# Projecting v inside the attention stage instead of beside q and k

## What was changed

The v units leave the projections, which keep q and k alone (33 units with the one for the window). In the attention stage TensorE projects v two tiles ahead of its use into the PSUM half that the second score buffer had; ScalarE takes the tanh, VectorE multiplies (silu as z times 1 + tanh(z/2), its factor taken into the later scale), and the queue of SyncE stores the tile and loads the window. The columns of Wv are put in the stored order on the host. Scores have one buffer instead of two, the mask two instead of three. Wv now stays in its space until the last v unit, so w1's groups 0 and 1 go elsewhere, and groups 2 to 7 are loaded later. In TensorE's loop a tile's transposes come before the next v unit, its products with v behind it. The loops over units are shortened from three units a tile to two.

```
-        units = [(p, t) for p in range(3) for t in range(4)]
-        units += [(p, t) for t in range(4, 14) for p in range(3)]
-        units += [(0, 14), (1, 14), (1, 16), (0, 15), (3, 0), (1, 15), (2, 14), (2, 15), (2, 16)]
+        units = [(p, t) for p in range(2) for t in range(4)]
+        units += [(p, t) for t in range(4, 15) for p in range(2)]
+        units += [(1, 16), (0, 15), (3, 0), (1, 15)]
...
+        W1POS = (2, 3, 0, 1, 4, 5, 6, 7)
...
         def scores(n):
-            return PA[:, (n % 2) * 1024:(n % 2 + 1) * 1024]
+            return PA[:, 0:1024]
...
@@ attention, SyncE @@
+                for x in range(NT + 1):
+                    sync.wait_ge(v_out, x + 1)
...
+                        sync.dma_start(out=v_s[8 + (x - 1) * 128:8 + x * 128, :], in_=vst[x % 2][:]).then_inc(v_st[x % 2], 16)
...
+                    if x >= 2:
+                        v_stored(x)
+                        v_load(x - 2)
+                v_load(NT - 1)
@@ attention, GpSimd @@
-                    if n in (1, 3, 5, 7):
-                        w1_load(gp, n // 2)
+                    if n in (2, 5):
+                        w1_load(gp, n // 3)
...
+                gp.wait_ge(v_mm, NT + 1)
+                w1_load(gp, 2)
@@ attention, VectorE @@
+                def v_silu(x):
+                    np_ = 128 if x else 16
+                    v.wait_ge(v_th, x + 1)
...
+                    v.scalar_tensor_tensor(vst[x % 2][0:np_, :], vth[0:np_, :], 1.0, pv[0:np_, :],
+                                           ALU.add, ALU.mult).then_inc(v_out, 1)
+                v_silu(0)
+                v_silu(1)
                 v.wait_ge(c_pad, 2)
                 for it in range(NT + 1):
...
+                    if it + 2 <= NT:
+                        v_silu(it + 2)
@@ attention, ScalarE @@
+                def v_tanh(x):
+                    np_ = 128 if x else 16
+                    a.wait_ge(v_mm, x + 1)
+                    if x >= 1:
+                        a.wait_ge(v_out, x)
+                    a.activation(vth[0:np_, :], pv[0:np_, :], AF.Tanh, scale=1.0 / 512.0).then_inc(v_th, 1)
+                v_tanh(0)
+                v_tanh(1)
+                for it in range(NT + 2):
...
+                    if it + 2 <= NT:
+                        v_tanh(it + 2)
+                    if it < NT:
+                        a.wait_ge(c_sh, it + 1)
+                        a.activation(lg[it % 3][:], lg[it % 3][:], AF.Exp).then_inc(c_exp, 1)
...
@@ attention, TensorE @@
+                def v_unit(x):
+                    m = 128 if x else 16
+                    if x >= 1:
+                        pe.wait_ge(v_out, x)
+                    for kc in range(EC):
...
+                            ins = pe.matmul(pv[0:m, s * 512:(s + 1) * 512], lhs,
+                                            wv[:, kc * E + s * 512:kc * E + (s + 1) * 512],
+                                            start=(kc == 0), stop=(kc == EC - 1))
+                    ins.then_inc(v_mm, 1)
+                pe.wait_ge(s_w[2], 16)
+                v_unit(0)
+                v_unit(1)
+                for it in range(NT + 2):
...
+                    if it + 2 <= NT:
+                        v_unit(it + 2)
+                    n = it + 1
+                    if n < NT:
+                        pe.wait_ge(c_lg, n)
+                        score_products(pe, n)
+                    if it == NT - 1:
+                        pe.wait_ge(f_w1ld[0], 16)
+                        pe.wait_ge(c_lg, NT)
+                        for g in range(2):
+                            w1_step(pe, g)
+                        pe.wait_ge(v_out, NT + 1)
+                        w1_step(pe, 2)
@@ feed-forward, GpSimd @@
-                    if st in (1, 9, 13, 17):
-                        w1_load(gp, {1: 4, 9: 5, 13: 6, 17: 7}[st])
+                    if st in (0, 3, 11, 14, 18):
+                        w1_load(gp, {0: 3, 3: 4, 11: 5, 14: 6, 18: 7}[st])
```

More of the change, by code:

```diff
@@ L144, in build_nc @@
         p_n = sem("p_n")
+        v_mm = sem("v_mm")
+        v_th = sem("v_th")
+        v_out = sem("v_out")
+        v_halo = sem("v_halo")
         v_st = [sem("v_st0"), sem("v_st1")]
@@ L205, in build_nc @@
         nb = [at("nb%d" % i, WORK + 24576 + 2048 * i, [128, E], BF16) for i in range(4)]
-        vst = [at("vst%d" % i, WORK + 32768 + 2048 * i, [128, E], BF16) for i in range(2)]
         SM = WORK + 36864
@@ L217, in build_nc @@
         xrs = [at("xrs%d" % i, SM + 1984 + 32 * i, [128, 1], F32) for i in range(2)]
-        xnhf = at("xnhf", SM + 2048, [128, EC * 16], BF16)
+        xnhf = at("xnhf", WORK + 41472, [128, EC * 16], BF16)
         htmp = at("htmp", SM + 2304, [128, 128], BF16)
@@ L261, in steps @@
         def steps(lag, late):
-            at = [(late.get(k, 3 * k - lag), k) for k in range(4, 17)]
+            at = [(late.get(k, 2 * k - lag), k) for k in range(4, 17)]
             return {i: [k for j, k in at if j == i] for i in range(NU + 5)}
[L265 to L268, removed]
+        stats_at = steps(7, {})
+        dev_at = steps(5, {})
+        norm_at = steps(5, {})
+        turn_at = steps(2, {15: 27, 16: 29})
         ev_x = {k: k for k in range(4)}
@@ L289, in heads @@
             return t[0:np_, :].rearrange("p (h d) -> p h d", d=D)
-        dm = [at("dm%d" % i, WORK + (40320, 30720, 33792)[i], [128, 768], F32) for i in range(3)]
+        dm = [at("dm%d" % i, WORK + (43008, 38400)[i], [128, 768], F32) for i in range(2)]
         EARLY = 3
+        W1POS = (2, 3, 0, 1, 4, 5, 6, 7)
         def ps1(g):
@@ L304, in w1_step @@
             for kc in range(EC):
-                ins = pe.matmul(ps1(g), w1t[:, (i // 4) * 4096 + kc * 512 + (i % 4) * 128:(i // 4) * 4096 + kc * 512 + (i % 4 + 1) * 128],
+                ins = pe.matmul(ps1(g), w1t[:, W1POS[i // 4] * 4096 + kc * 512 + (i % 4) * 128:W1POS[i // 4] * 4096 + kc * 512 + (i % 4 + 1) * 128],
                                 xnT[:, kc * T + s * SEC:kc * T + (s + 1) * SEC], start=(kc == 0), stop=(kc == EC - 1))
@@ L315, in scores @@
         def scores(n):
-            return PA[:, (n % 2) * 1024:(n % 2 + 1) * 1024]
+            return PA[:, 0:1024]
         def mask_arg(gp, n):
-            if n >= 3:
-                gp.wait_ge(c_lg, n - 2)
+            if n >= 2:
+                gp.wait_ge(c_lg, n - 1)
             hs = slice(n * H, (n + 1) * H)
-            graw.step(gp.tensor_tensor(hj(dm[n % 3]), cR[:].unsqueeze(1).broadcast_to([128, H, WK]),
+            graw.step(gp.tensor_tensor(hj(dm[n % 2]), cR[:].unsqueeze(1).broadcast_to([128, H, WK]),
                                        over_j(width[:, hs]), ALU.subtract))
             graw.join(gp)
-            gp.tensor_tensor(hj(dm[n % 3]), hj(dm[n % 3]), over_j(nshp[:, hs]), ALU.mult).then_inc(c_arg, 1)
+            gp.tensor_tensor(hj(dm[n % 2]), hj(dm[n % 2]), over_j(nshp[:, hs]), ALU.mult).then_inc(c_arg, 1)
         def mask(a, n):
             a.wait_ge(c_arg, n + 1)
-            a.activation(dm[n % 3][:], dm[n % 3][:], AF.Tanh).then_inc(c_tanh, 1)
+            a.activation(dm[n % 2][:], dm[n % 2][:], AF.Tanh).then_inc(c_tanh, 1)
         def score_products(pe, n):
@@ L357, in _ @@
                 for i in range(NU):
-                    p, t = units[i]
                     for k in norm_at[i]:
@@ L361, in _ @@
                             x_load(k + 3)
[L362 to L371, removed]
             @blk.gpsimd
@@ L378, in _ @@
                              in_=Wkv.rearrange("(kc p) j -> p kc j", p=128)[:, :, 0:E]).then_inc(s_w[1], 16)
+                gp.dma_start(out=wwinb[:].rearrange("p (kc j) -> p kc j", j=2 * H),
+                             in_=Wwin.rearrange("(kc p) j -> p kc j", p=128)).then_inc(s_wwin, 16)
                 gp.dma_start(out=wv[:].rearrange("p (kc j) -> p kc j", j=E),
                              in_=Wkv.rearrange("(kc p) j -> p kc j", p=128)[:, :, E:2 * E]).then_inc(s_w[2], 16)
-                gp.dma_start(out=wwinb[:].rearrange("p (kc j) -> p kc j", j=2 * H),
-                             in_=Wwin.rearrange("(kc p) j -> p kc j", p=128)).then_inc(s_wwin, 16)
                 gp.memset(cg0[:], -48.0)
@@ L556, in _ @@
                         a.wait_ge(p_mm, evicted[i])
[L557 to L571, removed]
+                        l = ln_of[i]
+                        if l >= 4:
+                            a.wait_ge(p_n, l - 3)
+                        a.activation(sv[l % 4][0:np_, :], slot(i)[0:np_, :], AF.Silu, scale=1.0 / 256.0).then_inc(p_silu, 1)
+                        if l >= 2:
+                            a.wait_ge(p_ssq, l - 1)
+                        a.wait_ge(p_silu, evicted[i])
+                        a.activation(sq[l % 2][0:np_, :], sv[l % 4][0:np_, :], AF.Square).then_inc(p_sq, 1)
                     if i == UW + 1:
@@ L620, in _ @@
                         p, t = units[i]
-                        w = (wq, wk, wv)[p]
+                        w = (wq, wk)[p]
                         m = rows_of(t)
```

(84 more changed lines are left out.)

## The program it belongs to

```
xn = layernorm(x)                                   # x: 4 x 4096 x 1024
q = ln(silu(xn @ Wq)); k = ln(silu(xn @ Wkv[:, :C])); v = silu(xn @ Wkv[:, C:])   # ln per head, 16 heads of 64
wp = silu(xn @ Wwin + bwin)                         # per row and head: width and sharpness of the window
scores[w] = q . k_pad[row + w] / 8                  # 17 positions, 8 to each side
attn = softmax(scores - (1 - sigmoid((width - |w - 8|) * sharp)) * 1e4)
out = sum over w of attn[w] * v_pad[row + w];  x += silu(out @ Wout)
h = fix(xn @ w1 + b1); h = fix(pwlin_gelu(h)); x += fix(h @ w2 + b2)    # fixed point, 8 bits
```

## Where the time went without the edit

| | before |
|---|---|
| time, median of 3 runs | 901.68 us (900.5 to 904.73) |
| profiled execution | 904.73 us, span of the core shown 903.2 us |
| TensorE busy | 775.3 us (86%) |
| VectorE busy | 654.7 us (72%) |
| ScalarE busy | 583.0 us (65%) |
| GpSimd busy | 370.6 us (41%) |
| moved by DMA | 113.06 MB, mean 125 GB/s |

### Profiler output for the unedited kernel

The page is one execution under the profiler, slowest core; times in us unless marked ns, Lnnn a source line. Parts: engine busy times, 40 slices in busy tenths (PEclk is TensorE's granted clock), DMA queues, the critical chain, the costliest instruction groups (busy, mean ns, idle before and its releaser), DMA issues.

```text
span 903.2 us, 17549 instructions; the slowest of 8 cores (886.1 to 903.2 us)
## 1 busy us (share of the span) xinstructions
PE 775.3 (86%) x5808; PEld 378.2 (42%) x5808; DVE 654.7 (72%) x838; ACT 583.0 (65%) x819; POOL 370.6 (41%) x265
## 2 busy tenths in 40 slices
PE   0796999997982566888889999999999999999998
PEld 0343444443541455533333444444444444444443
DVE  2396499986867999488887767767667988885422
ACT  1395888985983556677777776676666766767200
POOL 1042132331439652077777644344343444444100
PEclk9999899997995555799999999999999999999999
DMA  8964244441339943289864532523425325242792
GB/s 180 195 98 117 58 107 117 97 94 36 59 73 137 174 104 75 56 189 211 176 176 139 179 102 75 152 92 86 157 78 141 98 82 164 72 149 72 217 333 91
DMA packets 80936, 113.06 MB, mean 125 GB/s; under 512 B 7728, under 2 KB 56880, under 8 KB 80592
## 3 DMA queue, kind: packets, MB, share of 16 engines
q1 hardware_dynamic: 62752, 83.48, 30.8%
q0 software_dynamic: 15072, 25.23, 18.4%
q10 hardware_dynamic: 3024, 3.24, 1.1%
HBM read 116.15 MB, written 29.39 MB: 161 GB/s over the span
## 4 chain that ended last, share of the span: by engine, by line
PE 43%; DMA 4%; issue 4%; DVE 4%; ACT 2%; SPq 0%; DVEq 0%; ACTq 0%
PE PA L958 22%; PE PB L305 15%; PE PT L941 3%; PE PA L305 3%; DMA out<-xe 2%; DMA xe<-res 2%; DVE ghi L992 2%; DVE att L1043 1%; ACT ghi L1078 1%; ACT att L1084 1%; DVE hm L1036 1%; DVE yq L996 0%; ACT ix L1060 0%; SPq L866 0%; ACT glo L1075 0%
## 5 line engine op out<-in xcount | busy, mean ns | idle before, releaser
L1105 POOL TENSOR_TENSOR ghi<-ghi,glo 128x512 f32<-128x512 f32 x128 | 184.4, 1441 | 242.8 <-ACT ghi L1078 242.7
L305 PE MATMUL PB<-xnT,w1t 128*128 128x512 bf16 x768 | 181.4, 379 | 3.6 <-DVE hm L1036 3.6
L393 POOL TENSOR_TENSOR sv<-sv,bmean 128x1024 f32<-128x1024 f32 (+1 forms) x33 | 62.6, 1914 | 184.1 <-DVE bvar L442 184.1
L1060 ACT ACTIVATE ix<-PB,b1i 128x512 bf16<-128x512 f32 x96 | 65.9, 687 | 104.6 <-PE PB L305 74.7
L992 DVE SCALAR_TENSOR_TENSOR ghi<-hm,ghi 128x512 f32<-128x512 int32 x128 | 130.8, 1022 | 0.0
L1036 DVE SCALAR_TENSOR_TENSOR hm<-PB,b1s,ix 128x512 int32<-128x512 f32 x96 | 72.1, 751 | 64.8 <-ACT ix L1060 59.0
L958 PE MATMUL PA<-w2t,hidA 128*128 128x512 bf16 x496 | 118.1, 379 | 0.0
L305 PEld LDWEIGHTS PB<-xnT,w1t 128*128 128x128 bf16 x768 | 74.7, 98 | 95.4 <-issue 5.9
L996 DVE SCALAR_TENSOR_TENSOR yq<-glo,ghi 128x512 int32<-128x512 f32 x128 | 97.9, 765 | 0.2
L1075 ACT ACTIVATE glo<-ix,cg 128x512 f32<-128x512 bf16 x128 | 90.9, 710 | 0.3
L1078 ACT ACTIVATE ghi<-ix,cg 128x512 f32<-128x512 bf16 x128 | 90.8, 709 | 0.0
(11 more groups left out here) (115 smaller groups left out, 1227.2 us busy)
## 6 DMA issues: line engine op xcount, KB each, us to landing
w2t<-w2b SPq DMA_DIRECT2D x98, 256.0 KB, 3.0
xr<-xm SPq DMA_DIRECT2D x16, 512.0 KB, 7.1
w2b<-w POOLq DMA_DIRECT2D x16, 512.0 KB, 6.3
w1t<-w POOLq DMA_DIRECT2D x8, 1024.0 KB, 12.4
xe<-xm SPq DMA_DIRECT2D x32, 256.0 KB, 4.1
res<-att SPq DMA_DIRECT2D x32, 256.0 KB, 4.5
w2big<-w2b SPq DMA_DIRECT2D x14, 512.0 KB, 11.7
vw<-v_s SPq DMA_DIRECT2D x32, 192.0 KB, 3.8
```

Of the source, the lines that this page charges most:

```text
L305: ins = pe.matmul(ps1(g), w1t[:, (i // 4) * 4096 + kc * 512 + (i % 4) * 128:(i // 4) * 4096 + kc * 512 + (i % 4 + 1) * 128], xnT[:, kc * T ...
L393: gp.tensor_tensor(s, s, m.unsqueeze(2).broadcast_to([np_, H, D]), ALU.subtract).then_inc(p_c, 1)
L1060: a.activation(ix[g % 3][:], ps1(g), AF.Identity, bias=b1i[:, g % FC:g % FC + 1], scale=1.0).then_inc(f_ix, 1)
L1105: gp.tensor_tensor(ghi[g % 3][:], ghi[g % 3][:], glo[g % 3][:], ALU.subtract).then_inc(f_dg, 1)
```

## A guess before measuring

VectorE was taken as the nearer limit in the projections and the outright bound of the attention stage. From 901.7 us, minus 24 for the projections, plus 29 for attention and 12 for its clock: about 918 us, between 890 and 948.

## Timing with the edit

The edit cost 3.5% of the run time.

The changed kernel takes 935.51 us (median) against 903.2 us of the kernel before in the same comparison: a ratio of 1.0354, 95% interval 1.0321 to 1.0387. The profiled execution took 934.96 us, its slowest core 933.4 us.

The account below looks back on a forecast made before the run.

Parts of the forecast that it names:

- the projections should end about 24 us earlier: Projections: taking v out was to end them about 24 us earlier, VectorE being the nearer limit.
- the steady part: Projections, eleven tiles: VectorE's work stays, so only its idle tenth can be won, about 10 us.
- a block of four v units: Projections: this block, with VectorE busy 5.18 us in 20, was to go almost wholly, about 12 us.
- the tail: End of the projections: the last k tile's normalisation, covered by v units before, now stands bare; 2 us counted.
- So 29 us are added at the full clock: Attention stage: 21 us of VectorE steps plus 12 us of v units ahead of the loop, some 4 hidden.
- 12 for the clock: Attention loop: a 0.50 clock would cost some 50 us more; dense v units lift it, so a quarter, 12 us.
- VectorE's step: Attention loop: one more VectorE step a tile over 1,024 PSUM columns, 1.3 us each, 21 us for 16 tiles.
- The two units ahead of the loop: Before the attention loop: two v units in one PSUM buffer, 12 us, some 4 hidden behind the stage's start.
- The loads of w1 ... I count nothing for them: Moved w1 loads: they go where TensorE did not wait for them, so no time was counted.

## Afterwards

### Why the prediction had the direction and half the size

The forecast was 918 us, between 890 and 948; the time is 935.51 us, 32.3 us over the 903.2 of before where 16 were forecast.

**The main cause.** The kernel is slower because the attention stage, which VectorE already filled, took in v and became 37.4 us longer (mean of the eight cores), while the projections, which v left, became only 6.5 us shorter. In the attention stage a tile went from 5.79 to 6.91 us with VectorE's product of 1.21 us, and back to 5.78 us with that product left out. The projections could not become much shorter because ScalarE became their limit: regrouping two units a tile instead of three pulled two square roots apart, ScalarE changed its activation table four times a tile instead of twice, and was busy 97.75 of 100 us. With the roots put side by side again and nothing else changed, ScalarE was busy 79.99 of 100 us, the projections ended 11.9 us earlier, and the kernel took 927.55 us. The page "ScalarE: Activation LUTs" of the Trainium skill, section "Table sets: the hidden batching unit", has the rule that calls are to be batched by table set; this case agrees, with 61 loads of 1.28 us in the projections against 35 with the roots side by side.

**The step that failed: "the projections should end about 24 us earlier".** They ended 6.5 us earlier. The 24 us were 10 for the steady part, 12 for a block of four v units and 2 for the tail, in the belief that VectorE was the nearer limit and that its work would be the floor. The block came true: on the cores shown the normalisation of tile 6 begins at 80.76 instead of 95.79 us. So did the tail: from the end of the last full k unit's products to the first score products it was 17.3 us after 19.0. The steady part went the other way: 10 us were to be won, but a tile went from 12.59 to 13.31 us. The profile before had the warning: ScalarE was busy 88.12 of 100 us in that stretch, as full as VectorE (88.59), and in the 20 us from which the prediction read VectorE's 17.88 it stood at 18.44. With the silu of v gone its work should have fallen. It rose, because two loads of 1.28 us a tile outweigh the 1.02 us of the silu. With the roots together a tile took 12.21 us and the projections were 18.4 us shorter than before, so 11.9 of the 17.5 us that were missing are the table loads. Most of the rest is that even then a tile was only 0.38 us shorter than before, some 4 us over eleven tiles (an estimate) where 10 were forecast.

**"So 29 us are added at the full clock", and 12 for the clock: near in sum by luck, wrong in its parts.** 41 us were forecast for the stage, 37.4 came; a term that was not needed made up for two that were too small or missing.
- VectorE's step was priced at 1.3 us, 21 us in all. It measured 1.21 us, and the loop from the first to the last logits grew by 17.5 us. Mechanism and price were right, the sum a little high. With the step left out the kernel took 920.13 us, and its mean end came 16.8 us earlier; but 8.0 of these lie ahead of the second tile, where VectorE no longer had to wait for the first v units, and 8.9 in the loop behind.
- The 12 us for a low clock in the loop were not needed: with a dense v unit in every tile the granted clock was 0.91 to 0.93 from 280 to 340 us and 1.00 from 340 to 400, where it had been 0.50 over most of the stage.
- The two units ahead of the loop were priced at 12 us, with 4 of them hidden. The stretch from the first score products to the first logits grew by 15.7 us, from 3.8 to 19.5. On the core shown the two units took 17.1 us: the clock was low (0.76 from 260 to 280 us), so that the products of a unit lasted 5.3 to 5.4 instead of 3.6 us, a table load of 1.28 us stood ahead of the first tanh, and nothing was hidden. With these products done at the end of the projections the stretch was 8.3 us and the kernel took 931.11 us.
- The end of the stage, from the last logits to the product with Wout, grew by 4.2 us, which was not foreseen. On every core TensorE waits there 4.0 to 6.5 us for the load of a window of v, and on none before the change. Whether the round trip of v alone makes this wait, or a load of weights beside it, was not tried.

**"The loads of w1 ... I count nothing for them": right for the time, as far as was tried.** The feed-forward part took 521.0 us after 520.9. Inside the loop some tiles were longer where a w1 load met the v traffic; with the first two loads moved ahead of the loop TensorE's waits for v fell from 7.2 to 0.4 us on one core, and the time stayed at 937.36 us.

The gains of the single runs can't simply be added. Putting the roots together brought the mean end 10.1 us earlier, moving the first v products 7.8 us, and leaving out VectorE's step 16.8 us, against 31.0 us that were lost; but 8.0 of the 16.8 come from the same start of the stage as the 7.8. What the three would give together was not run.

### What to carry to other kernels

When an operation leaves a software-pipelined loop, the offsets that placed the others in it change too: look at which functions of ScalarE now alternate, and count table loads a tile before and after. Work that moves from a stage with several nearly full engines to one that a single engine fills costs nearly its full length there (1.13 of 1.21 us a tile here), and gives back only up to the next full engine where it left. A producer that runs "two tiles ahead" has to fill that lead at the start; do it in the gaps of the stage before, with a buffer for each, and don't put its steps ahead of the consumer's first one on an engine that takes its work in order.

### What the runs showed of the hardware

The granted clock changed with what TensorE had just done. In the tail of the projections it waited (idle 5.4, 4.4 and 1.4 us before three transposes), the clock was 0.63 from 240 to 260 us, and the v unit behind it took 5.4 us for sixteen matmuls: the lower level of 1.2 GHz for most of it. In the loop, with one dense unit a tile, the clock was 1.00 from 340 us on, and a unit took 3.6 us. In the projections TensorE's busy time fell from 94.23 to 74.95 of 100 us and the clock from 1.00 to 0.90; ScalarE held the tile there, at 97.75 of 100.

VectorE's shift of the logits (L748) takes 1.87 us in the loop, beside a mask step of GpSimd, and 0.96 us at its end, where GpSimd has no masks left:

```profile
344.96 1.48 POOL L332 TENSOR_TENSOR dm<-dm,nshp 128x768 f32<-128x768 f32 x1
...
386.85 0.96 DVE L748 TENSOR_TENSOR lg<-lg,nmx 128x768 f32<-128x768 f32 x1
```

GpSimd's mask step at 344.96 runs until 346.44, and the shift that began at 345.38 lasts until 347.25. The Trainium skill's page "SBUF — State Buffer", section "SBUF: two separate sides", says that the two engines hold a shared port pair in turn, each for a whole instruction, where VectorE's step has two inputs in SBUF and GpSimd's reads SBUF; the two lengths agree with that. By it, 0.9 us of the 6.91 us tile would be this wait; no run took GpSimd's step away to show it.
